# A cross-attention and memory feed-forward stage whose turns are cut anew, with attention two batches ahead

### What does this kernel compute?

```python
# x: 16 batches of 256 tokens x 256, ctx: 16 x 77 x 256, all f32
x = x + L0_xattn(layernorm(x), ctx)      # 16 heads over 77 keys
x = x + L0_ffn(layernorm(x))             # the stage that changes, with the line above
...                                      # three more pairs of attention and feed-forward
```

### Which lines change?

The attention of the first stage runs two batches ahead instead of one: two attentions stand alone at the start, and the last two rounds have none. The queries, the similarities and the selection of the first half are made in the round before theirs. A round has eight turns; `accumulate` of the first half is spread over turns 1 to 4, one head behind two gated products each, and the second half's four heads stand together in turn 6. The sums of a half now wait for the same head's turn of the half before. The transposes of `C` use one bank (5) in four uses, the addition to X comes in the next round, and `CT` gets a place of its own beside `E`. VectorE waits for all of X before the first attention. The helpers of the turns before are removed; of what is removed only the banks are shown.

```diff
...
         qT, sims = area.take(4, TOK), area.take(NT, 2, PH, NKEYS)
         below = Area(AT_L1A)
         S = [below.take(PROWS, NKEYS) for _ in range(PH)]
-        at = below.at
         E = [below.take(NEXP) for _ in range(2)]
-        CT = view(at, (NEXP // P, TOK))
+        CT = below.take(NEXP // P, TOK)
         assert below.at <= AT_L1A + L1F_W
...
-        BANK = {0: 7, 1: 4, 2: 5, 3: 5, 4: 7, 5: 4, 6: 5, 7: 7}
+        BANK = {0: 7, 1: 4, 2: 5, 3: 7, 4: 4, 5: 5, 6: 7, 7: 4}
+        Q_BANKS = (4, 7)
         KEY_BANK = (7, 4)
-        DOWN_BANKS = ((4, 5), (7, 4))
-        TURN_BANKS = ((5, 7), (4, 5))
+        DOWN_BANKS = ((5, 7), (4, 5))
...
-        plan_uses(sf, nb, {4: "q m1 s1 m5 w0 w1 c1", 5: "q m2 m3 m6 w0 c0 c1", 6: "Y", 7: "T m0 s0 m4 m7 w1 c0"},
+        plan_uses(sf, nb, {4: "q s1 m1 m4 m7 w1", 5: "m2 m5 w0 w1 c00 c01 c10 c11", 6: "Y", 7: "T q s0 m0 m3 m6 w0"},
...
+        def queries_pe(pe, i):
+            need_hT(pe, sf, i)
+            for q, b in enumerate(Q_BANKS):
+                free(pe, b, i, "q")
+                for x in range(2):
+                    c = 2 * q + x
+                    for k in range(KD):
+                        ins = pe.matmul(psum[:, b, x * TOK:(x + 1) * TOK], wt["wq"][:, k, c * P:(c + 1) * P], hT[:, k, :],
+                                        start=k == 0, stop=k == KD - 1)
+                ins.then_inc(B[b].ready, 1)
+        def keys_pe(pe, i, j):
+            b = KEY_BANK[j]
+            taken(pe, KEY_BANK[1 - j], i, "q")
+            free(pe, b, i, f"s{j}")
+            for c in range(4):
+                ins = pe.matmul(psum[:, b, c * P:(c + 1) * P], qT[:, c, j * P:(j + 1) * P], wt["keys"][:, c, :],
+                                start=True, stop=True)
+            ins.then_inc(B[b].ready, 1)
+        def pe_start(pe):
+            transpose_h(pe, sf, 0)
+            queries_pe(pe, 0)
+            keys_pe(pe, 0, 0)
+            keys_pe(pe, 0, 1)
...
+            def gated(j):
+                if j == 0:
+                    free(pe, 6, i, "Y")
+                    for m in (6, 7):
+                        taken(pe, BANK[m], i, f"m{m}")
+                for m in range(NC):
+                    pe.matmul(psum[:, 6, j * D:(j + 1) * D], hid[:, m, j * P:(j + 1) * P], wt["wd"][:, m, :],
+                              start=m == 0, stop=False)
+            def turn(j, q):
+                if q == 0:
+                    pe.wait_ge(C_l.ready, C_l.n(sf, i, f"t{j}") + 1)
+                free(pe, 5, i, f"c{j}{q}")
+                for m in range(4):
+                    e = q * 4 + m
+                    ins = pe.transpose(psum[:, 5, m * P:(m + 1) * P], C[j][:, e * P:(e + 1) * P], ident)
+                ins.then_inc(B[5].ready, 1)
+            def with_up(j, q):
+                taken(pe, 5, i, f"c{j}{q}")
+                for m in range(4):
+                    e = q * 4 + m
+                    ins = pe.matmul(psum[:, 6, j * D:(j + 1) * D], CT[:, e, j * P:(j + 1) * P], wt["up"][:, e, :],
+                                    start=False, stop=e == NEXP // P - 1)
+                return ins
+            for m in range(0, NC, 2):
                 gate_up(m)
...
+                gate_up(m + 1)
+                yield
             with_down(0)
...
             with_down(1)
...
             if more:
                 transpose_h(pe, sf, i + 1)
             yield
...
+            if more:
+                queries_pe(pe, i + 1)
+            yield
+            gated(0)
+            turn(0, 0)
+            if more:
+                keys_pe(pe, i + 1, 0)
+                keys_pe(pe, i + 1, 1)
+            turn(0, 1)
+            with_up(0, 0)
+            with_up(0, 1)
+            yield
+            gated(1)
+            turn(1, 0)
+            turn(1, 1)
+            with_up(1, 0)
+            with_up(1, 1).then_inc(B[6].ready, 1)
+            yield
...
+        def exps(act, i, j, heads, first=False):
+            if heads[0] == 0:
+                act.wait_ge(shifted_l.ready, shifted_l.n(sf, i, f"t{j}") + 1)
+                act.activation(e8[:, j], shifted[:, j], ACT.Exp).then_inc(e8_l.ready, 1)
+            for hh in heads:
+                act.wait_ge(S_l.ready, S_l.n(sf, i, f"{j}{hh}") + 1)
+                if not first:
+                    act.wait_ge(G_l.ready, G_l.n(sf, i, f"{j}{hh}") - 1)
+                act.activation(E[hh % 2], S[hh].rearrange("p a b -> p (a b)"), ACT.Exp, bias=ntop[:, j, hh:hh + 1]).then_inc(E_l.ready, 1)
+        def act_start(act):
+            copy_hT(act, sf, 0)
+            queries_act(act, 0)
+            take_sims(act, 0, 0)
+            take_sims(act, 0, 1)
+            exps(act, 0, 0, (0, 1), first=True)
...
             silu(0)
...
             silu(1)
+            yield
             silu(2)
...
             silu(3)
+            exps(act, i, 0, (2,))
+            yield
             silu(4)
...
             silu(5)
+            exps(act, i, 0, (3,))
+            yield
             silu(6)
             silu(7)
             yield
             silu_w(0)
...
             silu_w(1)
...
             if more:
                 copy_hT(act, sf, i + 1)
...
+            exps(act, i, 1, (0, 1))
+            yield
+            if more:
+                queries_act(act, i + 1)
+            exps(act, i, 1, (2, 3))
+            yield
+            copy_CT(0, 0)
+            if more:
+                take_sims(act, i + 1, 0)
+                take_sims(act, i + 1, 1)
+            copy_CT(0, 1)
+            yield
+            copy_CT(1, 0)
+            copy_CT(1, 1)
+            if more:
+                exps(act, i + 1, 0, (0, 1))
+            yield
...
+        def sums(pool, i, j, heads=range(PH), first=False):
+            b = KEY_BANK[j]
+            taken(pool, b, i, f"s{j}")
+            for hh in heads:
+                if not first:
+                    pool.wait_ge(picked_l.ready, picked_l.n(sf, i, f"{j}{hh}") - PH + 1)
+                x = sims[:, j, 0, hh, 0:PROWS].unsqueeze(2).broadcast_to([P, PROWS, NKEYS])
+                y = sims[:, j, 1, hh, :].unsqueeze(1).broadcast_to([P, PROWS, NKEYS])
+                pool.tensor_tensor(S[hh], x, y, ALU.add).then_inc(S_l.ready, 1)
...
         def pool_ffn(pool, i, more):
...
+            yield
+            yield
+            sums(pool, i, 1, (0, 1))
+            yield
             if more:
                 ln_power(pool, sf, i + 1)
+            sums(pool, i, 1, (2, 3))
+            yield
+            yield
+            yield
+            if more:
+                sums(pool, i + 1, 0)
+            yield
             yield
...
+        def add_dve(dve, i):
+            ready(dve, 6, i, "Y")
+            x = X[:, i].rearrange("p a b -> p (a b)")
+            dve.tensor_tensor(x, bank(6), x, ALU.add).then_inc(B[6].free, 1)
+            taken(dve, 6, i, "Y")
+            dve.tensor_tensor(X[:, i], X[:, i], row("L0f_bd").unsqueeze(1).broadcast_to([P, NT, D]), ALU.add).then_inc(updated, 1)
+        def dve_start(dve):
+            step = steps[0]
+            dve.wait_ge(attended, 1)
+            ln_stats(dve, sf, 0, step, X[:, 0])
+            ln_apply(dve, sf, 0, X[:, 0])
+            select(dve, 0, 0, step)
+        def dve_ffn(dve, i, more, first):
             step = steps[0]
             hidden(dve, i, 0)
...
             hidden(dve, i, 1)
...
             normalise(dve, i, 0, step)
             accumulate(dve, i, 0, 0, step)
+            yield
+            hidden(dve, i, 2)
+            hidden(dve, i, 3)
+            if not first:
+                add_dve(dve, i - 1)
             accumulate(dve, i, 0, 1, step)
             yield
+            hidden(dve, i, 4)
+            hidden(dve, i, 5)
             accumulate(dve, i, 0, 2, step)
...
+            yield
+            hidden(dve, i, 6)
+            hidden(dve, i, 7)
             if more:
                 dve.wait_ge(attended, i + 2)
                 dve.memset(pad[:, 5:6], 0.0)
                 ln_stats(dve, sf, i + 1, step, X[:, i + 1])
                 ln_apply(dve, sf, i + 1, X[:, i + 1])
...
+            accumulate(dve, i, 0, 3, step)
+            yield
+            select(dve, i, 1, step)
+            combine(dve, i, 0, step)
+            yield
+            normalise(dve, i, 1, step)
+            for hh in range(PH):
+                accumulate(dve, i, 1, hh, step)
+            yield
+            combine(dve, i, 1, step)
+            yield
+            if more:
+                select(dve, i + 1, 0, step)
+            else:
+                add_dve(dve, i)
+            yield
+        def alone(name, eng):
+            for _ in cross[name + "_first"](eng):
+                pass
+            for i in range(2):
+                for part in (cross[name + "_scores"](eng, i), cross[name + "_values"](eng, i, True)):
+                    for _ in part:
+                        pass
+        def loops(eng):
+            yield 0
+            with eng.Fori(1, nb - 3) as i:
+                yield i
+            yield from range(nb - 3, nb)
```

(205 more changed lines are left out.)

5 lines of the change are left out of this document (2 added, 3 removed).

### Where does the old version spend its time?

One profiled execution on the slowest core, in us unless ns is written; L12 is line 12 of the kernel. 1 busy time (PEld: TensorE's weight loads), 2 busy tenths in 40 slices (PEclk: granted clock), 3 DMA queues, 4 the chain that ended last, 5 costly groups with the idle time before them and its releaser, 6 DMA issues.

```text
span 5323.6 us, 71943 instructions
## 1 busy us (share of the span) xinstructions
PE 4305.2 (81%) x24996; PEld 3123.7 (59%) x24996; DVE 2542.4 (48%) x6085; ACT 1910.3 (36%) x3961; POOL 916.1 (17%) x806
## 2 busy tenths in 40 slices
PE   5787787786778888888888888777677788689997
PEld 4565565565656566666656666555455555476665
DVE  5667667765334344434444444377622355431113
ACT  3444444543334444444444444222222233112221
POOL 1212221221021222112222121100000000040004
PEclk9998998998779899998989889788788899689999
DMA  3000000000100000000000000100000001111113
GB/s 101 1 1 1 1 1 1 1 0 34 44 2 1 1 1 1 1 1 1 1 1 1 1 1 1 58 3 4 1 0 0 29 24 43 67 64 36 46 46 109
DMA packets 73841, 97.60 MB, mean 18 GB/s; under 512 B 8045, under 2 KB 62337, under 8 KB 73473
## 3 DMA queue, kind: packets, MB, share of 16 engines
q1 hardware_dynamic: 63648, 74.08, 4.2%
q0 software_dynamic: 6144, 16.79, 1.0%
q10 hardware_dynamic: 3808, 3.67, 0.2%
HBM read 63.31 MB, written 31.20 MB: 18 GB/s over the span
## 4 chain that ended last, share of the span: by engine, by line
PE 45%; issue 24%; DVE 19%; ACT 6%; POOL 4%; DMA 0%; DVEq 0%; SPq 0%; ACTq 0%; POOLq 0%; another core or an unknown queue 0%
PE psum L2317 6%; PE psum L1580 5%; PE psum L2432 4%; DVE arena L2170 4%; DVE arena L2161 3%; PE psum L2026 2%; PE psum L1595 2%; PE psum L2443 2%; DVE arena L766 2%; PE psum L598 2%; POOL small L2531 2%; PE psum L1958 2%; ACT arena L2478 2%; PE psum L1552 1%; ACT arena L658 1%
## 5 line engine op out<-in xcount | busy, mean ns | idle before, releaser
L2317 PE MATMUL psum<-arena,hT 128*128 128x512 f32 x768 | 390.6, 664 | 38.5 <-ACT hT L2455 38.5
L2432 PE MATMUL psum<-arena 128*128 128x256 f32 (+1 forms) x1536 | 375.1, 401 | 47.9 <-ACT arena L2500 47.9
L2432 PEld LDWEIGHTS psum<-arena 128*128 128x128 f32 (+1 forms) x1536 | 285.1, 190 | 133.1 <-ACT arena L2500 56.4
L370 POOL TENSOR_TENSOR rstd<-variance,minus_half 128x2 f32<-128x2 f32 x128 | 91.0, 711 | 1348.9 <-DVE variance L356 1348.9
L2111 POOL TENSOR_TENSOR arena<-arena 128x1024 f32<-128x1024 f32 x128 | 245.6, 1933 | 426.2 <-ACT arena L2047 290.7
L2317 PEld LDWEIGHTS psum<-arena,hT 128*128 128x128 f32 x768 | 159.6, 215 | 231.5 <-issue 227.2
L1978 PE MATMUL psum<-arena,hT 128*128 128x512 f32 x256 | 149.0, 737 | 177.4 <-DVE arena L2128 177.4
L2478 ACT ACTIVATE arena<-arena,small 128x256 f32<-128x256 f32 (+1 forms) x512 | 225.0, 443 | 137.6 <-DVE small L2600 137.5
L1580 PE MATMUL psum<-arena 128*128 x568 | 266.9, 592 | 0.0
L1958 PE MATMUL psum<-hT,arena 128*128 128x256 f32 x1024 | 233.0, 381 | 0.9 <-DVE arena L2128 0.9
L2531 POOL TENSOR_TENSOR small<-small,minus_half 128x16 f32<-128x16 f32 x64 | 209.6, 3275 | 129.4 <-DVE small L2561 129.4
(11 more groups left out here) (313 smaller groups left out, 9339.4 us busy)
## 6 DMA issues: line engine op xcount, KB each, us to landing
arena<-L_sorted SPq DMA_DIRECT2D x71, 128.0 KB, 2.1
L_sorted_out<-arena SPq DMA_DIRECT2D x71, 128.0 KB, 1.7
L_sorted<-arena SPq DMA_DIRECT2D x17, 512.0 KB, 6.3
arena<-in_ctx SPq DMA_DIRECT2D x64, 77.0 KB
arena<-in_L3f_g SPq DMA_DIRECT2D x9, 512.0 KB, 7.8
arena<-in_L3f_u SPq DMA_DIRECT2D x9, 512.0 KB, 8.0
arena<-in_L3f_d SPq DMA_DIRECT2D x9, 512.0 KB, 9.1
out<-X SPq DMA_DIRECT2D x16, 256.0 KB, 2.6
```

The costliest lines, as they stand in the source:

```text
L2317: ins = pe.matmul(bank(c0 + c), hT[:, k, j * P:(j + 1) * P], wt["wqkv"][:, k, c * INNER:(c + 1) * INNER], start=k == 0, stop=k == KD - 1)
L2432: ins = pe.matmul(psum[0:M, c0 + c, 0:TOK], wt["w1"][:, k, at + m * P:at + m * P + M], hsT[:, k, :], start=k == 0, stop=k == KD - 1)
```

### How long did it take before?

| what | value |
|---|---|
| median of 3 runs | 5324.59 us (5322.28 to 5333.22) |
| the profiled execution's own time | 5325.4 us |
| its span in the profile | 5323.6 us |
| first stage, from its first matmul to its last addition to X | 24.72 us to 1316.55 us |
| one round of it (364.73 to 443.28 us) | 78.55 us: PE 62.04, DVE 55.12, ACT 36.91, POOL 17.39 busy |
| granted TensorE clock in that round, and over the program | 0.91 and 0.888 of full speed |

### What happened to the run time?

Faster: a run takes 1.7% less time than it did.

The changed kernel took 5235.72 us (median of 4 runs, 5223.3 to 5238.4) against 5323.43 us of the kernel before beside it; the ratio is 0.9829, 95% interval 0.9807 to 0.9852. The predicted time was 5235 us. The sum behind it did not come out term by term, as the profile shows.

The account below looks back on a forecast made before the run. Neither TensorE (62.04 us) nor VectorE (55.12) fills a 78.55 us round; they wait in turn. Start 122, fourteen rounds of 71 (994) and 110 end the first stage near 1226, 90 less: 5235 us, range 5165 to 5300.

Parts of the forecast that it names:

- The idle 10.86 us before the `down` products: TensorE's longest idle time in a first-stage round, 10.86 us, was to go with gated products ahead of each accumulation.
- A wait arises at the round's end: At the round's end, last transposes, `up` and first gate products follow the second combination; new VectorE idle of 10 to 12 us.
- TensorE waits some 8 us, a round is 71 us: Mid-round TensorE waits some 8 us for exponentials and the combination; a round takes about 71 us, 7.5 less.
- VectorE stays at 55 to 58 us busy: Per first-stage round: first half's sums still collide with accumulations, second half's mostly fall behind them; VectorE about 55 to 58 us.
- Round 0 starts near 122 us, the last two rounds take 110, the stage ends at 1226: First stage's ends: start near 122 us, two rounds without attention 110, end near 1226 us, 90 less than before.
- Later stages keep their time: Stages after the first were to take as long as before.
- The way to the slower side, all eight accumulations beside GpSimd: GpSimd's sums hit all eight accumulations; round 79 us or more, whole about 5345 us; slower had chance 0.09.

### Why the time was right and the reason was not

The changed kernel took 5235.72 us and 5235 were predicted, but some terms of the sum were too low and others too high, and that they met is luck.

The main cause of the gain is that one stretch of each round became shorter: from the end of VectorE's second combination (the second half's `C` times its weights) to the next round's first hidden row. TensorE works in it, VectorE has little to do. It took 25.4 us in the kernel before and 20.7 in the mean of twelve rounds in the changed one; the rest of the round, VectorE's chain from first hidden row to second combination, took 53.1 and 52.5 us. So 4.7 of the 5.4 us that a round lost lie in the stretch. In a round of 71.3 us, whose stretch is 19.8 us, the two traces show what left it: the next batch's queries (3.5 us) and the transposes ahead of them (0.4), which now run inside the round before, and 2.3 us of the first half's transposes and `up` products, since the first half's combination is made earlier and no longer right before the second half's; 0.6 us came back elsewhere in the stretch.

An experiment bears out that the work in this stretch sets the round: with the next batch's queries and similarities put behind the last `up` products, and what hangs on them with them, the changed kernel took 5421.62 us, with a stretch of 33.1, a chain of 52.3 and a round of 85.3 us. It lost more than the gain, for in this form the first silus also wait behind the selection's exponentials, which they did not in the kernel before. How the 4.7 us divide between the queries and the earlier combination is read from the traces; no run undid either alone. The selection of the first half left the chain, but the chain fell by 0.6 us only, with the addition to X (1.4 us) moved into it.

Point by point, as the prediction had it:

- **The idle 10.86 us before the `down` products go, and that is the gain.** They went, but as the reason this step failed. With only that order changed in the kernel before, the wait fell to 0.1 us a round, and the round by 2.4 us, from 78.56 to 76.16; the time fell to 5287.09 from 5330.84 us, 0.7% where the whole change gave 1.7%. Per round 7.0 us came back as waits for ScalarE's exponentials and 3.6 us as longer busy time of TensorE; its wait of 2.5 us for the combination went too. In the changed kernel half of the new order even costs: with the last two accumulations of the first half back ahead of hidden rows 4 to 7, it took 5215.33 us, and a round 70.4 instead of 73.1. The traces show a way: the later last accumulation holds back the second half's selection, its exponentials stand ahead of the attention's on ScalarE, and TensorE's mix waits 3.32 us for those; with the two accumulations put back that wait was gone. An idle time read from the profile was taken for a saving, though VectorE's own chain, from first hidden row to second combination, took 53.1 us of the 78.55 with only some 6 us of gaps in it.
- **A wait arises at the round's end; VectorE stands idle 10 to 12 us there.** The idle time is there, but it is not new. In the stretch from the second combination to the first hidden row VectorE stood idle for 16.1 us in the kernel before and for 15.3 in the changed one; only its last gap grew, from 6.51 to 9.29 us.
- **TensorE waits some 8 us, a round is 71 us.** The waits were 8.0 us in a round of 71.3. The mean over all fourteen rounds was (1138.4 - 119.9) / 14 = 72.75 us; the term that was mis-sized is TensorE's busy time, 64.0 and not 62.0 us a round. After the 3.32 us wait for exponentials the granted clock fell to 0.50: eight matmuls of the mix took 1.15 instead of 0.64 us, and part of the next products ran slower too.
- **VectorE stays at 55 to 58 us busy.** It fell to 49.9: the second half's accumulations stay free of GpSimd's sums, as the prediction had said, and one of the first half's four and the selection are free of them too. With GpSimd's sums moved back beside the selection, VectorE was busy for 53.35 us, the round stayed at 71.33 us and the whole took 5237.95 us: 3.4 us more of VectorE's work cost nothing there.
- **Round 0 starts near 122 us, the last two rounds take 110, the stage ends at 1226.** Start 119.9 and last rounds 106.7 us were near; with the longer rounds the stage ended at 1245.2, 71.4 us earlier than before instead of 90.
- **Later stages keep their time.** They ended 15.6 us to the good in the profiled pair, 15.1 of it in L1f, whose code is the same. L1f took 1912.9 us before and 1909.5 with the order alone in the old kernel; in the four traces with the new first stage 1889.7 to 1897.8. TensorE's granted clock there is 0.91 instead of 0.90. Why it differs was not settled; these are single traces, and the four runs of the changed kernel spread over 15 us (5223.3 to 5238.4). So two errors in the profiled pair, 19 us in the first stage and 16 behind it, cancelled to a time that looks exact.
- **The way to the slower side, all eight accumulations beside GpSimd,** did not come: three of eight in the round of 71.3 us.

What attention two ahead is worth by itself was not tried: without it the next batch's queries have no input in time, so it stands as what makes the gain possible, argued and not measured. Its price is seen: round 0's first gate products start at 119.9 us, with two attentions and a selection ahead of them, where they started at 71.9 in the kernel before.

### What carries over to other kernels?

A wait on the busiest engine is a saving only if nothing else holds the round: follow one turn of the loop through all engines, and find the stretch in which one works and the others have run dry. The work to move is what stands in that stretch and could have been done a round earlier. When a kernel has several parts in one change, undo each by itself: here one part, put elsewhere, cost more than the whole gain, and half of another, undone, gave 20 us more.

### What did the runs show of the hardware?

In two traces with about the same idle time TensorE's busy time for the same products differed by 2.9 us a round. With 9.1 us idle a round, among it 3.3 us before the mix, the granted clock was 0.92 and the products took 64.0 us; with 9.4 us idle, none of it before the mix, it was 0.96 and 61.1 us. After the 3.3 us in which TensorE stood idle, the mix began at a granted clock of 1.00 (456.2 to 457.9 us), which is 2.4 GHz, and went on at 0.50 (458.5 to 461.1 us), which is 1.2 GHz; groups of eight matmuls then started 0.85 us apart instead of 0.43. That the place of the idle time is the cause is read from these two traces and not tried by itself.

Beside GpSimd's sums a VectorE accumulation from two 128x1024 inputs took 3.03 us and 1.29 without; a 128x4 scalar operation took 1.11 us and 0.17 without. The Trainium skill, in "SBUF — State Buffer", section "Who interferes with whom", says that a VectorE instruction with two SBUF inputs contends with a GpSimd instruction that reads SBUF; its section "Summary: rules for kernel authors" says that the second one to issue blocks until the first is done. For the accumulation the trace agrees in size: 1.29 us and one sum of 1.90 us make 3.19, near the 3.03 measured. It does not show which came first: the accumulation's row starts at 429.44 us and the sum's at 429.48.
